# Products of constant ones on TensorE between the attention stage and the first full cross step

**Trace summary.** The page is one execution under the profiler, slowest core; times in us unless marked ns, Lnnn a source line. Parts: engine busy times, 40 slices in busy tenths (PEclk is TensorE's granted clock), DMA queues, the critical chain, the costliest instruction groups (busy, mean ns, idle before and its releaser), DMA issues. The chain is left out here.

```text
span 1316.8 us, 44420 instructions
## 1 busy us (share of the span) xinstructions
PE 1268.0 (96%) x19156; PEld 1119.3 (85%) x19156; DVE 938.0 (71%) x2159; ACT 578.3 (44%) x1180; POOL 433.8 (33%) x419
## 2 busy tenths in 40 slices
PE   7899999999999999999999999996799999999995
PEld 5788888888888888888888888885799999999995
DVE  3566666666666666666666666685499999999996
ACT  3333323323233222332223323221588888888882
POOL 0121212111021110211202102110368777777785
PEclk9999999999999999999999999998799999999998
DMA  5001111110110101101011010012111222212111
GB/s 183 18 20 42 36 49 35 26 35 18 43 34 24 37 18 43 34 22 40 18 42 35 19 42 18 26 43 59 31 33 57 63 64 64 64 64 64 64 37 45
DMA packets 57513, 56.16 MB, mean 43 GB/s; under 512 B 9283, under 2 KB 51686, under 8 KB 57318
## 3 DMA queue, kind: packets, MB, share of 16 engines
q1 hardware_dynamic: 57046, 52.80, 13.5%
q10 hardware_dynamic: 272, 0.52, 0.1%
HBM read 36.51 MB, written 16.78 MB: 40 GB/s over the span
## 5 line engine op out<-in xcount | busy, mean ns | idle before, releaser
L655 POOL TENSOR_TENSOR prob<-prob,rowinv 128x512 f32<-128x512 f32 x64 | 67.3, 1052 | 477.1 <-DVE rowinv L537 477.1
L283 PE MATMUL proj_ps<-xT_hi,w_hi 128*128 128x512 f32 x512 | 208.5, 407 | 11.0 <-DVE w_lo L572 9.7
L544 DVE STREAM_TRANSPOSE probT<-prob 32x512 f32<-32x512 f32 x256 | 180.0, 703 | 40.3 <-POOL prob L655 37.7
L283 PE MATMUL proj_ps<-xT_hi,w_lo 128*128 128x512 f32 x512 | 201.1, 393 | 0.0
L283 PE MATMUL proj_ps<-xT_lo,w_hi 128*128 128x512 f32 x512 | 200.3, 391 | 0.0
L347 PE MATMUL o_ps<-wo_hi,vecT_hi 128*128 128x256 f32 x512 | 143.3, 280 | 2.8 <-DVE vecT_lo L593 2.8
L347 PE MATMUL o_ps<-wo_hi,vecT_lo 128*128 128x256 f32 x512 | 143.1, 279 | 0.0
L347 PE MATMUL o_ps<-wo_lo,vecT_hi 128*128 128x256 f32 x512 | 142.8, 279 | 0.0
L444 ACT ACTIVATE prob<-prob 128x512 f32<-128x512 f32 x64 | 40.4, 632 | 222.5 <-DVE prob L528 222.5
L523 DVE TENSOR_REDUCE rowmax<-score_ps 128x16 f32<-128x512 f32 x64 | 44.3, 692 | 110.2 <-PE score_ps L316 110.1
L283 PEld LDWEIGHTS proj_ps<-xT_hi,w_hi 128*128 128x128 f32 x512 | 96.6, 189 | 30.5 <-issue 11.8
(11 more groups left out here) (161 smaller groups left out, 3337.6 us busy)
## 6 DMA issues: line engine op xcount, KB each, us to landing
x_cols<-in_xT_dram SPq DMA_DIRECT2D x16, 512.0 KB, 4.2
x_res<-in_x_rows_dram SPq DMA_DIRECT2D x64, 128.0 KB, 2.1
y_rows<-y_nat SPq DMA_DIRECT2D x256, 32.0 KB, 1.6
c_nat<-y_rows SPq DMA_DIRECT2D x32, 256.0 KB, 2.7
out_dram<-y SPq DMA_DIRECT2D x64, 128.0 KB, 1.8
cqT<-in_ctxT_dram SPq DMA_DIRECT2D x32, 77.0 KB, 2.4
q_nat<-in_ctx_dram SPq DMA_DIRECT2D x32, 77.0 KB
qT<-in_L_attn_Wkv_dram SPq DMA_DIRECT2D x2, 512.0 KB, 8.7
```

The costliest lines, as they stand in the source:

```text
L283: ins = pe.matmul(dst[:], w[:, j, k, cols], t[:, k, :], start=(m == 0), stop=(m == 5))
L544: ins = dve.transpose(probT[b * L:(b + 1) * L, :, (b % 2) * L:(b % 2 + 1) * L], prob[b * L:(b + 1) * L, :, :])
L655: pool.tensor_tensor(prob[:], prob[:], rowinv[:].unsqueeze(2).broadcast_to([P, NH, L]), ALU.mult).then_inc(prob_done, 1)
```

**Timings so far.**

- time, median of 3: 1318.89 us
- time of the profiled execution: 1318.59 us
- its span: 1316.8 us
- mean granted TensorE clock: 0.985
- PE busy: 1268.0 us (96%)
- DVE busy: 938.0 us (71%)
- ACT busy: 578.3 us (44%)
- POOL busy: 433.8 us (33%)

**Task.**

```python
x = layernorm(x + attention(x, Wq, Wkv, Wo))          # 16 heads of 64
# cross step, for each of the 32 entries: c = x (256 x 256), q = ctx (77 x 256)
s = (c @ w_c + b_c)[:, :, None] + (q @ w_q + b_q)[:, None, :] + einsum('bcd,bqd,d->bcq', c, q, w_cq) + b_cq
a = softmax(s, axis=2);  c2q = einsum('bcq,bqd->bcd', a, q)
b_att = softmax(max(s, axis=2), axis=1);  q2c = einsum('bc,bcd->bd', b_att, c)[:, None, :]
x = layernorm(x + concat([c, c2q, c * c2q, c * q2c]) @ W_l.T + b_l)
# soft tree of depth 8: 255 sigmoid gates, 256 leaves
leaf_prob = products of sigmoid((x @ Wq.T) @ routers.T) along each path
x = layernorm(x + (leaf_prob @ leaf_values) @ Wout_w.T + Wout_b)
```

**Modification.** TensorE gets float32 matmuls of a 128 x 128 tile of ones with itself, whose results nobody reads. 14 stand at the end of the first block, after the last output projection. In the second block 14 stand ahead of the first step, 2 after the turning of c in each of the steps t = -2 and t = -1, 6 in step t = -1 before a and the row maxima are turned, 1 before attend in that step, and 2 at the start of step t = 0. They write to vecT_ps and out_ps. No wait, and no instruction of another engine, is changed.

```diff
--- before.py
+++ after.py
@@ -34,6 +34,8 @@
 NCH = 8
 BANKS = 3
 W23_AT, LEAF_AT = BT, 2 * BT
+END_PRODUCTS = 14
+FILL_PRODUCTS = {"y": 14, "c": 2, "a": 6, "u": 1, "z": 2}
 TAIL = NT - BT
 AHEAD = QK + 2 + 2
 PER_T = 6
@@ -406,6 +408,8 @@
                     project_qk(q + 3)
                 fuse_leaves(1)
                 project_out(NT - 1)
+                for _ in range(END_PRODUCTS):
+                    pe.matmul(vecT_ps[:, 0, 0:P], cst["ones"][:], cst["ones"][:], start=True, stop=True)
 
             def qk_home(q):
                 s, c = divmod(q, QK)
@@ -948,9 +952,18 @@
                                     lambda b, k: leaf_w[b][:, k, :], True, True)
                     ins.then_inc(tree_done, 1)
 
+                def constant_products(place):
+                    for _ in range(FILL_PRODUCTS[place]):
+                        pe.matmul(out_ps[:, 0, 0:P], cst["ones"][:], cst["ones"][:], start=True, stop=True)
+
+                constant_products("y")
                 for t in STEPS:
+                    if t == 0:
+                        constant_products("z")
                     if live(t):
                         project(t, 0)
+                    if t == -1:
+                        constant_products("a")
                     if live(t + 1):
                         turn_a_and_spread_max(t + 1)
                     if t == L:
@@ -959,6 +972,8 @@
                         turn_leaves(t - 2)
                     if live(t - 1) and t < L:
                         turn_y2(t - 1)
+                    if t == -1:
+                        constant_products("u")
                     if live(t + 1):
                         attend(t + 1)
                     if live(t):
@@ -967,6 +982,8 @@
                         turn_c(t + 2)
                     if live(t - 1):
                         gate(t - 1)
+                    if t < 0:
+                        constant_products("c")
                     if live(t + 2):
                         scores(t + 2)
                     if live(t - 2):
```

**Predicted.** From 909 to about 960 us one serial chain, not TensorE's throughput, was taken to bound the kernel. Savings of 0.5, 1.4, 1.4, 0.5, 0.4 and 1.2 less 0.5 gave 4.9 us: likeliest 1314.0 us, 8 in 10 between 1311.0 and 1318.0.

**Effect.** About level: a run takes 0.22% less time than it did.

The changed kernel takes 1316.80 us, the median of 18 executions (1313.48 to 1318.97), against 1319.28 us (18 executions, 1317.93 to 1320.98) before: a ratio of 0.9978, 95% interval 0.9971 to 0.9984; the two medians are 2.5 us apart. The executions of before lie within 3.1 us of each other, those of the changed kernel within 5.5 us. The profiled execution is one of the short ones: 1314.82 us, span 1313.0 us.

What follows compares the result with a forecast made beforehand.

Steps and rivals of the forecast that it cites:

- faster by over 0.2%: Forecast outcome for the whole kernel, given a chance of 0.76; within 0.2% had 0.17 and slower by over 0.2% had 0.07.
- The prices: Cost of a 128-column product on TensorE: about 0.28 us at full clock and 0.53 us at half, behind the chain savings.
- first turning: First turning of c on TensorE in the second block's start: 1.1 to 0.6 us if the clock holds, saves 0.5 us.
- first scores: First scores matmuls in the starting chain: 3.0 to 1.65 us at full clock, saves 1.4 us.
- turning of a: Turning a and the maxima on TensorE in the starting chain: 1.1 to 0.6 us, saves 0.5 us.
- attend: First attend: saves 0.9 us on TensorE, but VectorE's q2 chain then ends last, so 0.4 us counted.
- second scores: Second scores matmuls in the starting chain: same saving as the first scores, 1.4 us.
- the two products ahead of it: Two added products ahead of the first twelve full-step matmuls: cost 0.5 us, subtracted in the sum.
- The places: Leading products: 14 end near 913 us, before the last stores are issued, the next 14 near 918 us, before the load lands.
- The change of blocks: Strongest way to slower: clock falls there anyway, 14 products end 3.3 us after the load, others overrun 1.5 us; about 1323 us.
- The dip of the clock in step t = 1: Second dip, 947 to 950.6 us: costs about 1.6 us, nothing added in the wait ahead, left in the sum at its price.
- if the clock holds: Condition for the starting chain: TensorE stays at full clock, its links shorten, and 4.9 us are saved.

**Why the prediction came out as it did.**

The direction, the mechanism and the range (1311.0 to 1318.0 us) held; the likeliest time, 1314.0 us, was 2.8 us too low, and the saving half of what was forecast (2.5 instead of 4.9 us). The forecast outcome, faster by over 0.2%, was met only barely: the ratio is 0.9978, with an interval from 0.9971 to 0.9984. That the median lay inside the range is due in part to its width: no term of the sum was for executions that lose the clock. One step failed.

**The main cause of the gain is TensorE's clock.** Before, TensorE was idle for 9 us between the blocks, its granted clock fell from 1.00 to 0.50 (2.4 to 1.2 GHz) just after 913 us and stayed there until 936.9 us, over all the matmuls that start the pipeline. With the products it was at 1.00 from 913 to 940 us, and the stretch from the first transposes to the projection of step 2 took 36.77 us instead of 41.75 us. The links of the other engines did not change where they were compared: the first copy of c on ScalarE took 0.60 us before and after. With the 28 leading products alone the clock fell at 923.5 us, the stretch took 40.22 us and the kernel 1318.16 us; with the 13 products in the steps alone it was at half until 923.7 us, the stretch took 38.56 us and the kernel 1316.77 us (a trace of the faster of its two groups of executions). The Trainium skill, TensorE: Matmul & The Clock Gate, Part 1 (What's actually happening), says that the throttled state is the default and activity releases it; by that rule, products whose results nobody reads count as well as real ones, and the traces agree.

**The prices were right**, as far as the clock held. Forecast was 4.9 us for an execution in which the clock holds; 4.98 us was measured. To the end of the second copy of c, the copy behind the second turning of c, 2.8 us were forecast (first turning 0.5, first scores 1.4, turning of a 0.5, attend 0.4 because VectorE's q2 then ends last). That copy ended 931.51 - 918.25 = 13.26 us after the first transposes began, and after the change 929.65 - 919.20 = 10.45 us: 2.8 us. ScalarE's next step after attend did wait for VectorE's q, for 0.49 us. The first matmul of the full step came after 12.39 instead of 16.06 us, 3.7 us earlier, as forecast with the second scores (1.4) and the two products ahead of it (0.5). A product was taken to cost 0.28 us at full clock and cost 0.24 us; at half clock 0.53 us was forecast and measured.

**The places were right.** In the traced execution of 1314.82 us the 14 products at the end of the first block ended at 912.96 us (forecast: near 913), the next 14 at 917.91 us (forecast: near 918), before the load let the transposes start at 919.20 us. The change of blocks, feared as the way to a slower kernel, left TensorE idle for 1.6 us, and the clock fell in it in none of five traces. The dip of the clock in step t = 1 was left in the sum at its old price, and stayed: 947.1 to 950.6 us before, 942.3 to 945.6 us after.

**The step that failed is the condition, "if the clock holds", taken as met in the likeliest case.** The two products behind the second turning of c were said to "about fill" their wait. They fill 0.6 us; 2.2 us stay idle until ScalarE has copied c. The trace of before had 1.78 us of waiting there already, more than two products of 0.24 us can fill, and the idle time grew as TensorE's own work ahead of it got shorter. In two of five traces of the changed kernel the clock fell 0.7 and 1.8 us after that wait had ended, at 930.2 and 931.2 us, while TensorE was busy, and stayed at half for about 3.4 us; the stretch then took 38.4 and 38.5 us, so 1.7 us of the 5 were given back. Filling this wait points the same way: with 10 products there instead of 2 the kernel took 1315.29 us and none of six executions was above 1315.50 us; with that and more products ahead of it, none of six was above 1315.85 us; with more products only ahead of it, three of nine were still between 1317.1 and 1319.4 us. Of 26 executions of the changed kernel 14 were above 1316.2 us. None of the 14 was traced; if most of them had the fall, as two executions traced beside them, of 1316.34 and 1317.12 us, did, the median lies between the two kinds. The Trainium skill, TensorE: Matmul & The Clock Gate, Part 1 (What's actually happening), says that the point at which the clock rises at a kernel's start varies by 500 ns either way. In the five traces a fall in mid-kernel varies too: two falls, 1.0 us apart, and three executions with none.

Two small terms shift the rest. The sum was taken from 1318.89 us, the median of three executions, where 18 gave 1319.28 us: 0.4 us of the miss. And the start of the chain, taken to stay at 918.25 us, was at 918.64 to 919.20 us in the five traces of the changed kernel; whether the products have a part in that is not shown.

A fall of 1.7 us does not reach from 1314.5 to 1318 or 1319 us. A second source shows near the end of the kernel: in two of the five traces the clock was also at half for 3.4 us from about 1297 us, and the part from the projection of step 2 to the end took 358.0 instead of 357.0 us. The latest start, the longest stretch and the longest end found in these traces add up to a span of 1315.7 us, a time of about 1317.5 us by the 1.8 us between time and span. What made seven of the 26 executions longer than that stays open, since none of them was traced.

**What to carry to other kernels.**

Work that nobody reads, put into TensorE's waits, pays where the matmuls behind the wait are links of a serial chain and the clock would be down for them: here 41 products took 5 us off the 42 us in which the pipeline starts, in the executions in which the clock held. Only the last two lengthened the chain, by about 0.5 us; no wait was there for them to fill, and no run left them out alone. Fill the waits all the way along the chain, not only the longest: the leading half alone gave 1.5 us. Judge such a change by many executions, not by one trace; their mean clock helps, but it also counts falls elsewhere in the kernel. Ask of each remaining wait whether the clock survives it every time; filling the last wait of 2.2 us moved neither the best time nor the shortest stretch, but went with the absence of long executions: none of 12 above 1315.85 us, against 17 of 35 above 1316.2 us with the wait open.

**What the runs showed of the hardware that was not expected.**

- A fall of the clock can come after TensorE is at work again: 1.8 us after the end of a wait of 2.2 us, in uninterrupted matmuls at full clock. With the leading products alone it came 1 us into the wait behind the first scores.
- The same kernel has both outcomes. Two of five traces of the changed kernel had a fall at 930 to 931 us and three had none. With the products in the steps alone, seven executions lay at 1316.1 to 1317.1 us and four at 1319.2 to 1320.3 us, with nothing between. That the clock parts these two groups is likely by their mean clocks (0.988 to 0.990 and 0.985 to 0.986), but only one of the first was traced.
- Half-clock time that falls on idle engines costs nothing: with the products in the steps alone, the trace has a clock of 0.50 from about 913.4 us on, but TensorE's chain began only at 919.16 us, no later than in traces where the clock held up to there (918.64 to 919.53 us).
- A longer fall need not show in the time: near 40 us of the span the clock was at half for 6.8 us in one trace of the changed kernel and for 3.4 us in another, and the first transposes came at 918.64 and 919.20 us. What hid it stays open.
